# The norm row written by one DMA of 16-byte pieces, and the biases read behind the last chunk's high part

### Which function is being tuned?

```python
h = jnp.maximum(_layernorm(x), 0.0)
# graph layer: q, k from h; the product only enters as h (wq wk^T) h^T
alpha = softmax(maximum(q @ k.T, 0) * (adj != 0), axis=1)
x = x + alpha @ (h @ weight)
h = jnp.maximum(_layernorm(x), 0.0)
# attention with biases bq, bk, bv, bo, mask = adj
x = x + (softmax(where(mask == 0, -inf, q @ k.T * scale)) @ v) @ Wo + bo
```

### Which lines change?

Mean and variance stand beside each other in `mean_var`; the reciprocal root now overwrites the variance there, so that a partition's four values are 16 contiguous bytes, written by one DMA. The row read back has the order node, graph, kind, so `centre` and `scale_h0` read every fourth element of it, and each is two instructions, one a graph. The four biases' DMAs move from the head of ScalarE's program to behind the high part of M's last chunk. In the first step `normalise(g, 4)` moves from ahead of the second residual to behind the apply of the second norm.

```diff
-    norm_rows = nc.dram_tensor("norm_rows", [2, PAIR, P], F32)
+    norm_rows = nc.dram_tensor("norm_rows", [P, PAIR, 2], F32)
...
-        rstd = sb("rstd", [P, 2, PAIR])
...
-        norm_row = sb("norm_row", [P, 2, PAIR, P])
+        norm_row = sb("norm_row", [P, P, PAIR, 2])
...
+        def row_of(w, b):
+            return norm_row[:, :, b, w:w + 1].rearrange("p n w -> p w n").to_broadcast([P, C, P])
...
-                sp.dma_start(norm_rows[0].rearrange("b n -> n b"), mean_var[:, 0, :, 0],
-                             allow_slow_non_contiguous=True).then_inc(row_out, 16)
-                sp.dma_start(norm_rows[1].rearrange("b n -> n b"), rstd[:, 0],
-                             allow_slow_non_contiguous=True).then_inc(row_out, 16)
+                sp.dma_start(norm_rows[:], mean_var[:, 0]).then_inc(row_out, 16)
 
             def read_norm(n):
-                wait(sp, row_out, n, 32, -32)
+                wait(sp, row_out, n, 16, -16)
...
-                pool.tensor_tensor(rstd[:, which], var_eps[:, which], minus_half[:],
+                pool.tensor_tensor(mean_var[:, which, :, 1], var_eps[:, which], minus_half[:],
                                    ALU.pow).then_inc(ln_rstd[which], 1)
...
-                pool.tensor_tensor(xT_sb[:].rearrange("p c b n -> p c (b n)"),
-                                   xT_sb[:].rearrange("p c b n -> p c (b n)"),
-                                   norm_row[:, 0:1].rearrange("p w b n -> p w (b n)").to_broadcast([P, C, PAIR * P]),
-                                   ALU.subtract).then_inc(xT_centred, 1)
+                for b in range(PAIR):
+                    last = pool.tensor_tensor(xT_sb[:, :, b], xT_sb[:, :, b], row_of(0, b), ALU.subtract)
+                last.then_inc(xT_centred, 1)
...
         def _(act):
-            act.dma_start(bq[:], bq1.rearrange("(c p) -> p c", p=P),
-                          allow_slow_non_contiguous=True).then_inc(bias_in, 16)
-            act.dma_start(bk[:], bk1.rearrange("(c p) -> p c", p=P),
-                          allow_slow_non_contiguous=True).then_inc(bias_in, 16)
-            act.dma_start(bv[:], bv1.rearrange("(c p) -> p c", p=P),
-                          allow_slow_non_contiguous=True).then_inc(bias_in, 16)
-            act.dma_start(bo[:], bo1.rearrange("(a d) -> a d", a=1).to_broadcast([P, D])).then_inc(bias_in, 16)
...
             nc.scalar.activation(chunk_hi, raw_chunk, ACT.Copy).then_inc(chunk_hi_ready, 1)
+
+            act.dma_start(bq[:], bq1.rearrange("(c p) -> p c", p=P),
+                          allow_slow_non_contiguous=True).then_inc(bias_in, 16)
+            act.dma_start(bk[:], bk1.rearrange("(c p) -> p c", p=P),
+                          allow_slow_non_contiguous=True).then_inc(bias_in, 16)
+            act.dma_start(bv[:], bv1.rearrange("(c p) -> p c", p=P),
+                          allow_slow_non_contiguous=True).then_inc(bias_in, 16)
+            act.dma_start(bo[:], bo1.rearrange("(a d) -> a d", a=1).to_broadcast([P, D])).then_inc(bias_in, 16)
             relu_h0(0, 0)
...
-                                            rstd[:, which, b:b + 1],
+                                            mean_var[:, which, b, 1:2],
...
-                nc.vector.scalar_tensor_tensor(
-                    hT0[:].rearrange("p c b n -> p c (b n)"), xT_sb[:].rearrange("p c b n -> p c (b n)"), 0.0,
-                    norm_row[:, 1:2].rearrange("p w b n -> p w (b n)").to_broadcast([P, C, PAIR * P]),
-                    ALU.max, ALU.mult).then_inc(hT0_ready, 1)
+                for b in range(PAIR):
+                    last = nc.vector.scalar_tensor_tensor(hT0[:, :, b], xT_sb[:, :, b], 0.0, row_of(1, b),
+                                                          ALU.max, ALU.mult)
+                last.then_inc(hT0_ready, 1)
...
                 if not prev:
 
-                    normalise(g, 4)
                     residual0(n, 1 - parity, 1)
                     row_max(g, 6)
...
                     norm_apply(1, n, xs[:, 1 - parity], xn1)
+                    normalise(g, 4)
                     normalise(g, 5)
```

More of the change, by code:

```diff
@@ L294, in write_norm @@
                 sp.wait_ge(x_in, 16)
-                sp.dma_start(norm_rows[0].rearrange("b n -> n b"), mean_var[:, 0, :, 0],
-                             allow_slow_non_contiguous=True).then_inc(row_out, 16)
-                sp.dma_start(norm_rows[1].rearrange("b n -> n b"), rstd[:, 0],
-                             allow_slow_non_contiguous=True).then_inc(row_out, 16)
+                sp.dma_start(norm_rows[:], mean_var[:, 0]).then_inc(row_out, 16)
             def read_norm(n):
-                wait(sp, row_out, n, 32, -32)
+                wait(sp, row_out, n, 16, -16)
                 sp.wait_ge(x_in, 16)
-                sp.dma_start(norm_row[:].rearrange("p w b n -> p (w b n)"),
-                             norm_rows.rearrange("(a w) b n -> a (w b n)", a=1).to_broadcast([P, 2 * PAIR * P])
+                sp.dma_start(norm_row[:].rearrange("p n b w -> p (n b w)"),
+                             norm_rows.rearrange("(a n) b w -> a (n b w)", a=1).to_broadcast([P, 2 * PAIR * P])
                              ).then_inc(row_in, 16)
```

### What does the profiler show before the change?

One profiled execution on the slowest core, in us unless ns is written; L12 is line 12 of the kernel. 1 busy time (PEld: TensorE's weight loads), 2 busy tenths in 40 slices (PEclk: granted clock), 3 DMA queues, 4 the chain that ended last, 5 costly groups with the idle time before them and its releaser, 6 DMA issues.

```text
span 1501.2 us, 35585 instructions
## 1 busy us (share of the span) xinstructions
PE 1491.2 (99%) x13060; PEld 1333.6 (89%) x13060; DVE 1053.7 (70%) x2228; ACT 917.5 (61%) x3152; POOL 196.2 (13%) x133
## 2 busy tenths in 40 slices
PE   9999999999999999999999999999999999999999
PEld 6899888999888998889988899988899888999888
DVE  6966677766786666767667766677766677666775
ACT  4655575565665655756556656556565566565566
POOL 0111111011111111110111101111101111011100
PEclk9999999999999999999999999999999999999999
DMA  7102121111211121211112111121111221112100
GB/s 245 52 28 57 49 56 42 38 39 49 56 42 42 35 56 49 56 42 35 42 49 56 42 42 35 50 55 45 45 40 44 49 56 42 42 35 49 28 15 29
DMA packets 65510, 73.51 MB, mean 49 GB/s; under 512 B 21200, under 2 KB 37840, under 8 KB 65488
## 3 DMA queue, kind: packets, MB, share of 16 engines
q1 hardware_dynamic: 63760, 72.95, 17.8%
q10 hardware_dynamic: 1728, 0.27, 0.1%
HBM read 56.37 MB, written 16.84 MB: 49 GB/s over the span
## 4 chain that ended last, share of the span: by engine, by line
PE 93%; DVE 2%; DMA 2%; issue 2%; ACT 0%; POOL 0%; SPq 0%; another core or an unknown queue 0%; DVEq 0%; POOLq 0%; ACTq 0%
PE banks L920 34%; PE banks L931 12%; PE banks L932 11%; PE banks L933 11%; PE banks L1105 7%; PE banks L1077 4%; PE banks L1116 4%; PE banks L1004 4%; PE banks L943 2%; PE banks L1020 1%; PE banks L1021 1%; PE banks L1022 1%; DMA norm_rows<-rstd 1%; DMA probs<-in_L_gnn_wk 1%; DMA norm_row<-norm_rows 0%
## 5 line engine op out<-in xcount | busy, mean ns | idle before, releaser
L466 ACT ACTIVATE probs<-probs,nmax 128x128 f32<-128x128 f32 x1024 | 397.5, 397 | 61.2 <-DVE nmax L712 61.0
L707 DVE SCALAR_TENSOR_TENSOR probs<-banks,mask_add 128x512 f32<-128x512 f32 x256 | 169.7, 684 | 166.2 <-PE banks L1116 164.7
L466 ACT ACTIVATION_READ_ACCUMULATOR probs<-probs,nmax 128x1 f32 x1024 | 200.5, 196 | 0.7 <-issue 0.6
L719 DVE TENSOR_TENSOR probs<-probs,rsums 128x512 f32<-128x512 f32 x256 | 179.4, 701 | 8.7
L712 DVE TENSOR_REDUCE nmax<-probs 128x4 f32<-128x512 f32 x256 | 171.1, 678 | 1.2
L473 ACT ACTIVATE probs<-banks 128x512 f32<-128x512 f32 x256 | 144.6, 593 | 31.7 <-PE banks L1105 31.6
L931 PE MATMUL banks<-hT_hi,wq_hi 128*128 128x256 f32 x512 | 149.6, 292 | 0.0
L1105 PE MATMUL banks<-ident,probs 128*128 128x128 f32 x1024 | 146.0, 276 | 0.3 <-DVE probs L719 0.2
L932 PE MATMUL banks<-hT_lo,wq_hi 128*128 128x256 f32 x512 | 143.5, 280 | 0.0
L933 PE MATMUL banks<-hT_hi,wq_lo 128*128 128x256 f32 x512 | 143.4, 280 | 0.0
L933 PE MATMUL banks<-hT_hi,wk_lo 128*128 128x256 f32 x512 | 143.3, 280 | 0.0
(11 more groups left out here) (130 smaller groups left out, 3765.0 us busy)
## 6 DMA issues: line engine op xcount, KB each, us to landing
x_in_sb<-in_x SPq DMA_DIRECT2D x32, 512.0 KB, 3.3
out_x<-xs SPq DMA_DIRECT2D x31, 512.0 KB, 4.5
xT_sb<-in_xT SPq DMA_DIRECT2D x30, 512.0 KB, 3.3
norm_row<-norm_rows SPq DMA_DIRECT2D x30, 256.0 KB, 5.5
adj_sb<-in_adj SPq DMA_DIRECT2D x32, 128.0 KB, 2.1
adjT_sb<-in_adjT SPq DMA_DIRECT2D x32, 128.0 KB, 2.4
probs<-in_L_gnn_wq SPq DMA_DIRECT2D x4, 256.0 KB, 6.1
probs<-in_L_gnn_wk SPq DMA_DIRECT2D x4, 256.0 KB, 6.7
```

The source lines that it names most:

```text
L466: last = nc.scalar.activation(probs[:, u, j], probs[:, u, j], ACT.Exp, bias=nmax[:, u, j:j + 1], accum_out=sums[:, u, j:j + 1])
L707: nc.vector.scalar_tensor_tensor(probs[:, u], banks[:, 0:HC, i * P:(i + 1) * P], SCALE, mask_b, ALU.mult, ALU.add).then_inc(score_masked, 1)
L719: nc.vector.tensor_tensor(probs[:, u], probs[:, u], rsums[:, u].rearrange("p (h a) -> p h a", a=1).to_broadcast([P, HC, P]), ALU.mult).the ...
```

### What were the times without the change?

| what | value |
|---|---|
| median of 3 runs | 1498.74 us (1498.33 to 1499.33) |
| profiled execution's own time | 1503.39 us |
| its span | 1501.2 us |
| PE busy | 1491.2 us (99%) |
| PEld busy | 1333.6 us (89%) |
| DVE busy | 1053.7 us (70%) |
| ACT busy | 917.5 us (61%) |
| POOL busy | 196.2 us (13%) |
| granted TensorE clock, mean | 0.999 |

### What was predicted before the run?

The prediction took TensorE as the bound over the whole run and summed 1498.7 - 2.4 (first step) - 0.8 (first loads) = 1495.5 us, between 1493.6 and 1498.3, with nothing gained in the steady loop.

### Faster or slower?

The kernel needs nearly the same time, 0.19% more.

The kernel takes 1501.66 us (1501.03 to 1502.55, 16 runs) where the kernel before takes 1498.62 us (1497.74 to 1499.61, 16 runs): a ratio of 1.0019 with a 95% interval of 1.0012 to 1.0026. It is slower by 3.0 us.

A forecast was written before the change was run, and what follows sets the result against it.

The forecast's parts named there:

- Only a wait that is new can move the time: Steps from 100 to 1440 us: TensorE is busy 1338.23 of 1340 us, so the shorter row write buys nothing there.
- The first step with a look ahead: First step: earlier row, sooner centring and the moved product take away nearly all of TensorE's 2.48 us idle time, gaining 2.4 us.
- The biases moved behind the last chunk: First loads: without the biases' pieces in front, the last chunk's high part lands about 1 us sooner, gaining 0.8 us.
- The centring in two strided operations: Steady loop, GpSimd: two operations take about the same as the one of 2.41 us, and TensorE sees nothing.
- The strongest way to the other side: Loop: strided centring half as long again or more, 0.3 us new TensorE wait in 28 steps, 1504 us; slower by over 0.2%: 0.08.

### Why was the prediction wrong?

The forecast was 1495.5 us, 3.2 us faster; measured were 1501.66 us, 3.0 us slower. The main cause is one that the forecast didn't name: by dropping the 16-byte buffer rstd the change moved all buffers behind it by 32 bytes against the weights ahead of it. TensorE's projections with 256 columns of hT then run slower, and a step takes 46.00 in place of 45.86 us. The change with an unused buffer in rstd's place took 1496.62 us where the kernel before took 1497.75 us, while the change as it is lost 3.0 us to its kernel before: the place of the buffers costs 4.2 us. The kernel before with rstd merely allocated last took 1502.93 us, 5.2 us more than its 1497.75. What the change does on purpose is worth about 1497.75 - 1496.62 = 1.1 us, though the interval of that ratio (0.9984 to 1.0003) doesn't rule out that it is worth nothing.

The miss adds up from two terms, both told below: -3.2 us of forecast, + 4.2 us of addresses that stood in no term, + 2.3 us of the first step's gain that wasn't there, is + 3.3 us, beside the 3.0 measured.

The steps of the forecast one by one:

- "Only a wait that is new can move the time" in the loop, since TensorE is busy there throughout. This is the step that failed. There was no new wait, 1340.00 of 1340 us were busy, and yet the loop got longer: the matmuls themselves became slower, 282 ns in place of 280 ns in the mean of two groups. (The forecast also counted 28 steps between 100 and 1440 us; at 45.86 us each they are 29.)
- The first step with a look ahead was to gain 2.4 us, nearly all of TensorE's idle time of 2.48 us ahead of the transposes of xn. The mechanism was there: the row's read went out 3.0 us after the write in place of 11.3 us, and that idle time vanished. The size was wrong, since it was read from one execution in which that step was unusually long. In the kernel before with rstd allocated last, with the same order and the same row write, the idle time was 0.88 us, VectorE's product took 1.29 in place of 2.88 us, and the step took 34.42 us against 34.30 us after the change. By these two traces the gain is about 0.1 us. In the execution that the forecast read, the centring started 16.8 us into the step and in the other one 15.2 us, while VectorE's product began at 16.9 us in both and so was held longer; and after the idle time of 2.48 us TensorE's granted clock stood at 0.50 in the window from 78 to 80 us.
- The biases moved behind the last chunk were to make its load land 1 us sooner and gain 0.8 us. The chunk's high part started 2.6 us sooner, at 10.49 in place of 13.06 us, but in the same two traces the first product by M was no sooner (19.86 and 19.76 us). With this move alone undone, and the unused buffer in place, the kernel took 1497.64 in place of 1496.62 us, with overlapping intervals. The runs agree with the term and don't prove it.
- The centring in two strided operations was to take about as long as the one before, 2.41 us. It takes 2 x 1.57 = 3.1 us, and the scaling on VectorE 2 x 1.09 = 2.2 us in place of 1.22. The forecast was wrong on this length. As it also said, TensorE sees nothing of it: with the old addresses and all strided reads the step is 45.85 us.
- The strongest way to the other side, 1504 us by strided reads that make new waits, was not what happened, and that the time went the same way is chance. It wanted the centring half as long again; it is 0.3 times as long again, and its effect on the step is nil.

The reading of the profile before went wrong too: the profiled execution took 1503.39 us and the median 1498.74. That gap of 4.7 us is more than the whole forecast gain. It is found in the first step (37.16 us against 34.42 in the other execution with that order) and in two long steps of the loop (47.94 and 46.52 us beside 45.86), 2.7 us each time, a little more than the gap.

That VectorE's product is held while GpSimd centres is what the Trainium skill says on the page "SBUF — State Buffer", section "SBUF: two separate sides": the two share a pair of ports that one instruction takes whole. The traces agree: the product takes 0.69 us alone, and 2.88, 1.54 and 1.29 us when it begins beside the centring (before, after, and before with rstd allocated last). Each time it ends 0.5 to 0.6 us behind the centring instruction that was under way. The same page's "Specifications (TRN2)" speaks of lines of 16 bytes with a penalty for each access that goes to a new one. The scaling, which after the change reads one operand 16 bytes apart, agrees in its direction: 1092 ns for 512 elements after, 1218 ns for 1024 before. How much of this is the instruction's fixed part, now paid twice, no run here tells.

### What carries over to other kernels?

Where one engine is busy throughout, a change of a buffer's size, its removal or another order of allocation can change that engine's speed, and is best taken to do so until shown otherwise: compare the length of a step, and hold the addresses with an unused buffer when the code is to be judged alone. Ahead of reading a gain from a wait in a trace, compare the profiled execution's own time with the median; if they differ by more than the gain, look which steps are long, as the wait may belong to that execution only. And where a kernel is at such a bound, trying a few places of its buffers is cheap: with 64 unused bytes in rstd's place, which puts the buffers 32 bytes above their old places, the change took 1485.10 us beside 1498.32 for the kernel before. That is 13.2 us less, where the 16 unused bytes gave 1.1 us less, and far more than what the change was made for. Why that place is good stays open.

### What did the runs show of the hardware?

- TensorE's speed depends here on how far buffers stand from each other in a partition, in units as small as 32 bytes, with no wait and no lower clock in the profile. hT0_hi at 138144 bytes behind m_hi gives a step of 45.86 us, at 138112 bytes 46.01 us (with two different pairs of addresses), at 138176 bytes 45.46 us. All other buffers behind rstd's place moved along in these runs. With those behind hT1_lo alone back at their old places the step took 45.97 us. Which pairs of buffers count, whether they are TensorE's own operands, and whether other engines' accesses take part, wasn't tried.
- The row's write in 512 pieces of 4 bytes was followed by the read that waits for it after 11.3 and 10.2 us in the first step of two executions, the write in 128 pieces of 16 bytes after 3.0 us (the kernel after) and 2.6 to 3.0 us in five other executions.
- After an idle time of 2.48 us TensorE's granted clock averaged 0.72 from 76 to 78 us and was 0.50, its lower level of 1.2 GHz, from 78 to 80 us; after 0.88 us of idle time in the kernel before with rstd allocated last it stayed at 1.00 (2.4 GHz). The two windows of the kernel before (bounds, length, busy time of PE, PEld, DVE, ACT, POOL, granted clock, DMA share, GB/s):

```profile
76.00:78.00 2.00, 1.49 (x9) 1.52 (x10) 1.93 (x6) 0.26 (x1) 0.00 (x0) 0.72 0.00 0
78.00:80.00 2.00, 2.00 (x11) 2.00 (x10) 2.00 (x4) 1.55 (x4) 0.00 (x0) 0.50 0.03 8
```
